# One of eight gathered columns moved to TensorE in two attention layers, and the carry partly moved to ScalarE

### What does this kernel compute?

```python
def attention(x, Wq, Wk, Wv, Wo):          # layer 1; layer 5 is alike
    q = (x @ Wq).reshape(N, HEADS, D); k = ...; v = ...
    scores = jnp.einsum('ehd,ehd->eh', q[dst], k[src]) * inv_sqrt_d
    m = segment_max(scores, dst)
    e = jnp.exp(scores - m[dst])
    denom = segment_sum(e, dst)
    msg = segment_sum(e[:, :, None] * v[src], dst)
    return x + (msg / maximum(denom, 1e-16)) @ Wo
h = relu(layernorm(x)); x = x + layer(h)   # around the layers
```

### What was edited?

In layers 1 and 5 `COLS` goes from 8 to 7, and the last column of slots is picked on TensorE: per group, five one-hot matrices made on VectorE (`onehot`) times three bf16 parts of the table, 15 matmuls in all (`spread_rows`), after which VectorE picks one of five ranges by a product and a reduce (`choose`). In layer 5 the sum over slots moves from a VectorE reduce (`block_sums`) to eight matmuls with the identity, as layer 0 already does. In all three attention layers the carry's first step (`carry_in`) moves to ScalarE; the mask of the carry's factor (`carry_same`) becomes a term added ahead of the exponent (`carry_clip`), and the product with `valid` (`filled`) becomes a lower bound on the maximum in `less_max`.

```diff
-COLS = (0, R, R - PEC, R - PEC, R - PEC, R)
+COLS = (0, R - 1, R - PEC, R - PEC, R - PEC, R - 1)
...
+                def onehot(b, due):
+                    dve.wait_ge(s_lo[b], due)
+                    for k in range(LO):
+                        last = v.tensor_scalar(oh_a[:, k, :], lo_row_a[b][:, :], colid[:, k:k + 1], None, ALU.is_equal)
+                    last.then_inc(s_onehot, 1)
+                def choose(g, b, o):
+                    n = (l - 1) * G + g + 1
+                    dve.wait_ge(s_pg, (l - 1) * (G + 1) + g + 1)
+                    onehot((b + 1) % RING, o * 16 + 16 * ((l - 1) * (G + 1) // RING + (b + 1) // RING + 1))
+                    v.tensor_tensor(chosen_a[l], spread_a[l],
+                                    hi_sel_a[:, bass.ds(g, 1), :].rearrange("p g a -> p (g a)").unsqueeze(2).to_broadcast([P, HI, f]), ALU.mult).then_inc(s_chosen, 1)
+                    dve.wait_ge(s_chosen, n)
+                    v.tensor_reduce(rows[b][:, (R - 1) * f:R * f], chosen_a[l].rearrange("p a c -> p c a"), AX.X, ALU.add).then_inc(s_sel, 1)
+                    dve.wait_ge(s_sel, n)
...
                 def products(g, u, b, o):
...
-                        if not (isinstance(g, int) and g == 0 and a == 1):
-                            dve.wait_ge(s_part, n - 1 - G)
+                        choose(g, b, o)
+                        if l == 1 and not (isinstance(g, int) and g == 0):
+                            dve.wait_ge(s_part, g)
                         dve.wait_ge(s_q, n)
...
                 def less_max(g, u):
-                    v.tensor_tensor(dif[:, :, :], sc_of[u][:, :, :], stat[:, H:2 * H].unsqueeze(1).to_broadcast([P, R, H]), ALU.subtract).then_inc(s_dif, 1)
+                    v.scalar_tensor_tensor(dif[:, :, :], stat[:, H:2 * H].unsqueeze(1).to_broadcast([P, R, H]), LOW, sc_of[u][:, :, :], ALU.max, ALU.subtract).then_inc(s_dif, 1)
...
-                def filled(g):
-                    if l == 0:
-                        return
                     dve.wait_ge(s_exp, a * G + g + 1)
-                    v.tensor_tensor(ex[:, :, :], ex[:, :, :], slots(valid[:, bass.ds(g, 1), :]), ALU.mult).then_inc(s_ev, 1)
...
                 def weighted(g, u, b):
-                    full = wprod[u] if l == 0 else prod
+                    full = wprod[u if l == 0 else 1]
...
+                    if l == 5:
+                        dve.wait_ge(s_sums, G + g)
...
-                    v.tensor_reduce(part[:, 0:pf], prod[:, 0:R * pf].rearrange("p (r c) -> p c r", c=pf), AX.X, ALU.add).then_inc(s_part, 1)
+                    if l == 1:
+                        v.tensor_reduce(part[:, 0:pf], prod[:, 0:R * pf].rearrange("p (r c) -> p c r", c=pf), AX.X, ALU.add).then_inc(s_part, 1)
...
-                def carry_in(g):
-                    v.tensor_scalar(penr[:, :], same[0:H, bass.ds(g * P, P)], -1.0, BIG, ALU.add, ALU.mult).then_inc(s_penr, 1)
-                    v.tensor_copy(runmax[:, 0:1], runmax[:, P:P + 1]).then_inc(s_carry, 1)
...
-                    v.tensor_scalar(dd[:, 1, :], dd[:, 1, :], 0.0, None, ALU.min).then_inc(s_dd, 1)
-                def carry_same(g):
-                    dve.wait_ge(s_ww, a * G + g + 1)
-                    v.tensor_tensor(ww[:, 1, :], ww[:, 1, :], same[0:H, bass.ds(g * P, P)], ALU.mult).then_inc(s_w0, 1)
+                    v.scalar_tensor_tensor(dd[:, 1, :], dd[:, 1, :], 0.0, penr[:, :], ALU.min, ALU.add).then_inc(s_dd, 1)
...
                 def inward(g, u):
...
-                    if l:
-                        pe.wait_ge(s_part, n - G)
+                    if l == 1:
+                        pe.wait_ge(s_part, g + 1)
                         tr(bank[0][0:pf, 0:P], part[:, 0:pf], ident[:, :])
...
-                    if l == 0:
+                    if l != 1:
                         pe.wait_ge(s_wv, n)
                         for r in range(R):
-                            last = mm(num_of[u][:, 0:P], wprod[u][:, r * P:(r + 1) * P], ident[:, :], start=(r == 0), stop=(r == R - 1))
+                            last = mm(num_of[u][:, 0:P], wprod[1 if l else u][:, r * P:(r + 1) * P], ident[:, :], start=(r == 0), stop=(r == R - 1))
...
+                def spread_rows(g):
+                    pe.wait_ge(s_onehot, (l - 1) * (G + 1) + g + 1)
+                    if not (isinstance(g, int) and g == 0):
+                        pe.wait_ge(s_chosen, (l - 1) * G + g)
+                    table = xparts_a[l].rearrange("p k (a t) f -> p k t a f", t=LO)
+                    for k in range(LO):
+                        for part_x in range(3):
+                            last = mm(spread_a[l], oh_a[:, k, :], table[:, part_x, k, :, :],
+                                      start=(k == 0 and part_x == 0), stop=(k == LO - 1 and part_x == 2))
+                    last.then_inc(s_pg, 1)
                 def ask(g, u, o):
                     if l:
                         query(g, u, o)
+                        spread_rows(g)
...
+                def carry_in(g):                                   # on ScalarE
+                    if not (isinstance(g, int) and g == 0):
+                        act.wait_ge(s_dd, 3 * (a * G + g))
+                    cp(penr[:, :], same[0:H, bass.ds(g * P, P)], ACT.Identity, bias=less_big[:, 0:1], scale=BIG).then_inc(s_penr, 1)
+                    cp(runmax[:, 0:1], runmax[:, P:P + 1], ACT.Copy).then_inc(s_carry, 1)
...
                 def body(g, u, o):
                     exps(g)
                     carries(g - 1)
+                    carry_in(g)
                     outs(g - 2, u, o - 1)
                     spread(g - 1)
```

More of the change, by code:

```diff
@@ L46 @@
 SLOTS = NB * R + P * R
-COLS = (0, R, R - PEC, R - PEC, R - PEC, R)
+COLS = (0, R - 1, R - PEC, R - PEC, R - PEC, R - 1)
+LOW = -1.0e20
 TABW = F + H
@@ L194, in build @@
         idx_c = sb("idx_c", [P, G + RING, R], I32)
-        valid = sb("valid", [P, G, R])
         pen = sb("pen", [P, G, R])
@@ L231, in build @@
         part = carve2(P)
+        num1_end = carve2(NT * F)
         sc2 = carve2(R * H).rearrange("p (r h) -> p r h", h=H)
@@ L254, in build @@
         used = prod[:, 0:G * R].rearrange("p (g j) -> p g j", j=R)
+        less_big = sb("less_big", [H, 1])
+        hi_sel_a = sb("hi_sel_a", [P, G, HI], BF)
+        lo_ha = sb("lo_ha", [G, P], HF)
+        GF = {1: 2 * F, 5: F}
+        xparts_a = {l: comb[:, 0:NT * f * 3 // 2].bitcast(BF).rearrange("p (k t f) -> p k t f", k=3, f=f) for l, f in GF.items()}
+        rest_a = {1: wide[:, 1600:3200].rearrange("p (t f) -> p t f", f=2 * F), 5: num1_end.rearrange("p (t f) -> p t f", f=F)}
+        oh_a = comb[:, 2400:2400 + LO * 64].bitcast(BF).rearrange("p (k s) -> p k s", k=LO)
+        chosen_a = {l: comb[:, 2720:2720 + HI * f].rearrange("p (a c) -> p a c", c=f) for l, f in GF.items()}
+        spread_a = {l: bank[7][:, 0:HI * f].rearrange("p (a c) -> p a c", c=f) for l, f in GF.items()}
+        lo_row_a = [comb[:, 3040 + b * 64:3040 + (b + 1) * 64].bitcast(HF) for b in range(RING)]
+        s_loa = sem("s_loa"); s_load_a = sem("s_load_a")
         s_lod = sem("s_lod"); s_lo = [sem(f"s_lo{b}") for b in range(RING)]; s_loh = sem("s_loh")
@@ L450, in fetch_lo @@
                     if not (isinstance(g, int) and g < RING):
[L451 to L454, removed]
+                        sp.wait_ge(s_onehot, (l - 1) * (G + 1) + g + 1 - RING)
+                    elif l > 1:
+                        sp.wait_ge(s_onehot, (l - 1) * (G + 1))
+                    k, row, src = (P, lo_row_a[b], "lo_a") if l in ATT else (PEC * P, lo_row[b], "lo")
+                    sp.dma_start(row[:, :], D[src].rearrange("(a n) -> a n", a=1)[:, bass.ds(g * k, k)].to_broadcast([P, k])).then_inc(s_lo[b], 16)
                 if l not in ATT:
@@ L489, in blocks_out, with step @@
                 sp.wait_ge(s_tabw, tabw[l])
+                if l == 1:
+                    sp.wait_ge(s_load_a, 32)
                 for g in range(4):
+                    fetch_lo(g, g % RING)
                     fetch(g, g % 2, g // 2)
+                fetch_lo(4, 0)
                 store(0, 0, 0)
[L493 to L499, removed]
+                def step(g, b, u, o):
+                    fetch_lo(g + 4, b)
+                    fetch(g + 3, 1 - u, o + (3 + u) // 2)
+                    store(g, u, o)
+                for g in range(1, 4):
+                    step(g, g % RING, g % 2, g // 2)
+                with sp.Fori(0, (G - 7) // RING) as i:
+                    for m in range(RING):
+                        step(RING * i + 4 + m, m, m % 2, 2 * i + 2 + m // 2)
                 for g in range(G - 3, G):
@@ L522, in _ @@
                     load_loc()
+                    sp.wait_ge(s_loa, 1)
+                    sp.dma_start(D["lo_a"][0:G * P].rearrange("(g n) -> g n", g=G), lo_ha[:, :]).then_inc(s_load_a, 16)
+                    sp.dma_start(D["lo_a"][G * P:].rearrange("(a n) -> a n", a=1), zero[0:1, 0:P // 2].bitcast(HF)).then_inc(s_load_a, 16)
                     sp.wait_ge(s_loh, 1)
```

(100 more changed lines are left out.)

### What does the profiler show before the change?

How to read it: one execution, slowest core, us unless ns; L and a number is a source line. 1 busy time by engine, 2 the same in 40 slices (tenths; PEclk the granted TensorE clock), 3 DMA queues, 4 the chain that set the end, 5 groups by cost and what they waited for, 6 DMA issues and landing times.

```text
span 8983.5 us, 200411 instructions
## 1 busy us (share of the span) xinstructions
PE 5441.6 (61%) x65725; PEld 4520.2 (50%) x65725; DVE 5822.3 (65%) x21317; ACT 2437.4 (27%) x5374; POOL 6002.5 (67%) x6293
## 2 busy tenths in 40 slices
PE   3766656666658833333358886888868886333332
PEld 2666655565646621111147775777757775111111
DVE  8666655555569955555546664666646664788886
ACT  0222212222212210010025553555535553011110
POOL 2777767777732147777757775777757775677775
PEclk9998556656568855555578887888878887555555
DMA  1100020000021111111111111111111111111111
GB/s 58 46 2 2 2 27 16 16 16 16 16 49 45 45 46 30 30 30 30 30 21 24 24 24 20 24 24 24 24 20 24 24 24 25 32 26 26 26 26 27
DMA packets 484019, 234.23 MB, mean 26 GB/s; under 512 B 277194, under 2 KB 464180, under 8 KB 480979
## 3 DMA queue, kind: packets, MB, share of 16 engines
q0 software_dynamic: 200736, 110.14, 8.3%
q1 hardware_dynamic: 283224, 123.39, 5.7%
HBM read 162.38 MB, written 70.62 MB: 26 GB/s over the span
## 4 chain that ended last, share of the span: by engine, by line
POOL 42%; issue 16%; PE 2%; DVE 2%; DMA 1%; ACT 0%; POOLq 0%; SPq 0%; DVEq 0%; ACTq 0%
POOL rows L612 41%; POOL comb L622 1%; DMA rows<-d_tab,idx_st 1%; PE bank L1589 0%; PE bank L1591 0%; PE bank L1503 0%; PE bank L1418 0%; PE bank L1507 0%; DVE conv L1047 0%; POOLq L570 0%; PE bank L1407 0%; POOLq L324 0%; ACT ww L1661 0%; DVE conv L980 0%; PE bank L1550 0%
## 5 line engine op out<-in xcount | busy, mean ns | idle before, releaser
L612 POOL DMA_INDIRECT rows<-d_tab,idx_st x4182 | 3968.2, 949 | 1550.3 <-issue 1264.6
L1719 ACT ACTIVATE conv<-bank 128x512 f32<-128x512 f32 x1476 | 1371.4, 1082 | 953.7 <-PE bank L1527 904.5
L1550 PE MATMUL bank<-comb 128*128 128x160 bf16 x11160 | 1092.4, 271 | 226.5 <-DVE comb L1237 201.3
L587 POOL DMA_INDIRECT d_sorted<-row_st,pos_st x984 | 946.9, 962 | 337.8 <-issue 303.7
L1550 PEld LDWEIGHTS bank<-comb 128*128 128x128 bf16 x11160 | 1008.5, 116 | 273.7 <-DVE comb L1237 192.2
L1243 DVE TENSOR_TENSOR conv<-rows,bank 128x1024 f32<-128x1024 f32 x369 | 450.8, 1222 | 954.8 <-DMA rows<-d_tab,idx_st 954.7
L1450 PE MATMUL bank<-ww,sel 4*128 4x256 f32 x738 | 395.6, 631 | 1049.7 <-DVE ww L1077 1049.1
L587 POOL DMA_INDIRECT d_slots<-pay_st,pos_st x784 | 760.3, 970 | 250.3 <-issue 248.4
L1527 PE MATMUL bank<-fill,conv 32*128 32x64 f32 x23616 | 758.4, 276 | 207.8 <-DVE conv L1243 158.8
L1527 PEld LDWEIGHTS bank<-fill,conv 32*128 32x128 f32 x23616 | 709.2, 189 | 235.7 <-issue 206.3
L1375 PE MATMUL bank<-conv 128*128 128x25 f32 x3536 | 825.7, 350 | 0.0
(11 more groups left out here) (295 smaller groups left out, 11108.9 us busy)
## 6 DMA issues: line engine op xcount, KB each, us to landing
rows<-d_tab,idx_st POOLq DMA_INDIRECT x4182
comb<-d_lo SPq DMA_DIRECT2D x372, 64.0 KB
d_sorted<-comb SPq DMA_DIRECT2D x16, 1107.0 KB
rows<-d_sorted SPq DMA_DIRECT2D x123, 144.0 KB, 2.1
d_blk<-conv SPq DMA_DIRECT2D x246, 66.0 KB
d_sorted<-row_st,pos_st POOLq DMA_INDIRECT x984, 2.1
d_slots<-pay_st,pos_st POOLq DMA_INDIRECT x784, 2.1
window<-d_q SPq DMA_DIRECT2D x123, 64.0 KB
```

The source lines that it names most:

```text
L587: pool.indirect_dma_start(out=D["sorted" if k else "slots0"], out_offset=bass.IndirectOffsetOnAxis(ap=pos_st[u][:, j:j + 1], axis=0), in_= ...
L612: pool.indirect_dma_start(out=rows[b][:, r * f:(r + 1) * f], out_offset=None, in_=D[f"tab{l}"], in_offset=bass.IndirectOffsetOnAxis(ap=idx ...
L1550: last = mm(spread_x[:, j, :, :], oh[:, k, j * P:(j + 1) * P], xparts[:, part, :, :].rearrange("p (a k) f -> p k a f", k=LO)[:, k, :, :], ...
L1719: last = cp(view[:, i, :, :, :], bank[4 + i][:, :].rearrange("p (j b k) -> p j b k", j=R, k=16), ACT.Copy)
```

### How fast was the old version?

| what | before |
|---|---|
| share of the span: PE, DVE, ACT, POOL busy | 61%, 65%, 27%, 67% |
| chain that ended last: POOL, issue | 42%, 16% |
| gathers of rows (L612), all layers | 4182, 3968.2 us busy |
| granted TensorE clock in layers 1 and 5 | 0.50 |
| layer 5: a 128x128 f32 transpose of the statistics on PE (L1440) | 421 ns |
| layer 0: carry's first step on VectorE (L1052, L1053) | 192 and 134 ns |
| layer 0: carry mask on VectorE (L1077) | 285 ns |
| layer 1: valid product on VectorE (L1021) | 200 ns |

### What was expected?

The prediction took GpSimd's gathers to set the pace in layers 1 and 5 and VectorE in layer 0; 8973 - 140 - 125 - 45 + 10 = 8673 us, range 8590 to 8820 us.

### What happened to the run time?

Run time went down by 3.7%.

The changed kernel takes 8640.09 us (median of 4 runs, 8637.68 to 8641.98) against 8972.44 us of the kernel before on the same chip: a ratio of 0.9629, 95% interval 0.9612 to 0.9646. The profiled execution has a span of 8635.9 us against 8983.5 us, 347.6 us less.

A forecast was written before the change was run, and what follows sets the result against it.

The forecast's parts named there:

- Layer 1, 140 us forecast: Second attention layer: one gather less per group saves 140 us, of 154 us at best, staying near GpSimd's pace.
- Layer 5, 125 us forecast: Last attention layer: one gather less per group saves 125 us, of 154 us at best; VectorE needs about 8.0 us.
- Layer 0, 45 us forecast: First attention layer, paced by VectorE: 0.6 us less work a group saves 45 us, of up to 75 us.
- Preparing tables and indices, a cost of 10 us forecast: Preparing tables and one-hot indices for the pick gives back about 10 us.
- The way to the slower side: Clock stays 0.50: layer 5 a TensorE chain of 10.7 us a group, layer 1 gains nothing; about 9060 us; slower: 0.08.

### Why the forecast of 8673 us came out near 8640 us

The main cause is the one forecast: in layers 1 and 5 GpSimd's gathers set the pace, at 1.26 us each from start to start, and a group of 128 blocks needs seven instead of eight. With the eighth gather put back into the changed kernel, into a buffer that nobody reads, the two layers went from 1075 and 1073 us to 1223 and 1227 us, which were 1222 and 1229 us before the change, and the kernel from a ratio of 0.963 to the one before up to 0.997. The forecast range, 8590 to 8820 us, held the time. The four terms of the forecast fared differently; their measured sizes are differences of the two profiles.

- **Layer 1, 140 us forecast, 147 us measured.** Near in size: one gather less in 123 groups was worth 154 us at best, and the forecast took 14 us off because TensorE now does the 15 matmuls of the picked column ahead of the matmul that spreads the carry's factors (`rescale`, L1494). That delay is there in the trace, but GpSimd waited for nobody in this layer, so it did not set the pace. The timeline of layer 1 after shows it in two groups that follow each other (start us, duration us, engine, line, instruction, [idle before <- what ended it]; the first line begins within the 15 matmuls, so it has 8 of them):

```profile
3799.60 2.34 PE L1525 MATMUL bank<-comb 128*128 128x320 bf16 x8
...
3801.87 1.22 PE L1494 MATMUL bank<-ww,sel 4*128 4x256 f32 x2
3803.12 0.37 ACT L1733 ACTIVATE conv<-bank 32x256 f32<-32x256 f32 x1 [2.73 <-PE bank L1494]
3803.53 0.28 DVE L1142 TENSOR_TENSOR conv<-bank,conv 32x128 f32<-32x128 f32 x1 [1.78 <-ACT conv L1733]
...
3806.49 3.88 PE L1525 MATMUL bank<-comb 128*128 128x320 bf16 x15
...
3810.30 0.69 PE L1494 MATMUL bank<-ww,sel 4*128 4x256 f32 x2
...
3811.43 0.28 DVE L1142 TENSOR_TENSOR conv<-bank,conv 32x128 f32<-32x128 f32 x1 [0.23 <-ACT conv L1733]
```

  In the first group the 15 matmuls end late, the rescale takes 1.22 us (the granted clock is 0.50 there), and VectorE stands 1.78 us; in the second the rescale takes 0.69 us (clock 1.00), and it stands 0.23 us. Over 3600 to 3900 us these waits are 39.5 us, 1.16 us a group, and they fit into the time that VectorE would else have waited for the gathers, of which 8.4 us (0.25 us a group) are left: with one gather fewer still, layer 1 only went from 8.81 to 8.66 us a group. The 15 matmuls are not the only thing that makes the rescale late. They stand behind the queries in program order, and for these TensorE waits until the window of node rows has landed, 1.35 us a group over 3600 to 3900 us:

```profile
L1472 PE MATMUL bank<-window,spread_q 128*128 128x32 f32 x68 | 21.0, 401 | 45.9 <-DMA window<-d_q 45.9
```

  No run takes the two apart.

- **Layer 5, 125 us forecast, 155 us measured.** This was the step that missed most: it took almost 30 us off the 154 us for TensorE as a possible limit, which at a granted clock of 0.50 throughout was to have 9.4 us of work a group and 1.3 us through ScalarE and VectorE behind it. TensorE is busy 71% of a group of 8.80 us, about 6.2 us, with a granted clock of 0.78 where it was 0.50. The eight slot sums (the sum over the slots of a block, moved from VectorE to TensorE) took 3.3 us a group, as forecast (eight times 0.42 us); what came out shorter are the matmuls that were there before (3.1 us a group, now about 1.5) and the 15 new ones, 1.4 us on the mean and 1.20 us in a group where the clock was 1.00. The Trainium skill, page "TensorE: Matmul & The Clock Gate", section "What's actually happening", says that the throttled clock is the default and that activity releases it; the trace agrees, with 0.50 at 31% busy before and 0.78 at 71% after. VectorE hardly waits for what comes through TensorE in this layer, 0.3 us in 300 (L1142). Its waits from 7900 to 8200 us after:

```profile
DVE conv L1049 <- DVE rows L1018: 7.1, 34, 0.2
DVE conv L1142 <- ACT conv L1733: 0.3, 2, 0.2
DVE conv L1049 <- DMA rows<-d_tab,idx_st: 0.2, 1, 0.2
```

  What is close to the limit there is VectorE itself, which the forecast held to have room (8.0 us of 8.77). It is busy 8.22 us, and short gaps between its instructions, 19.9 us in 300 or 0.58 us a group, fill the rest: with one gather fewer still the layer takes 8.76 us a group. So the gain hung on two further parts of the change. With the slot sums put back on VectorE layer 5 took 1286 us, more than before the change, and with the carry's first step and mask put back on VectorE 1121 us.

- **Layer 0, 45 us forecast, 37 us measured, for a partly wrong reason.** Putting the carry's first step and mask back on VectorE returned the layer to 581 us, so VectorE's work was the pace, as said. The three instructions taken off it last 0.61 us together, 75 us in 123 groups, and the forecast put down what it expected to lose of that to TensorE. The trace shows VectorE waiting only 4.4 us in 67 groups for factors that come through it, about 8 us in the layer. Most of the rest is that VectorE's records overlap: in 300 us of layer 0 before, their durations add up to about 340 us, so 0.61 us of durations taken out is less than that in time. The clip that took up the mask also grew, from 215 to 279 ns. VectorE's busy time fell from 4.57 to 4.19 us a group, and its idle time rose by 0.08 us.

- **Preparing tables and indices, a cost of 10 us forecast.** The stretch ahead of layer 1 grew by 4.9 us, that ahead of layer 5 not at all.

Most of the errors went the same way: layers 1 and 5 gave 37 us more than said and the preparation cost less, and only layer 0 gave 8 us less. So the total missed by 33 us, about as much as layer 5 alone. The way to the slower side, TensorE at 0.50 throughout with about 9060 us, did not come about: with the eight sums and the 15 matmuls added to each group of layer 5 the clock stood at 0.78, and with the sums put back on VectorE at 0.55.

### What carries over to other kernels?

Where one engine issues at a fixed rate per item and waits for nobody, the gain of dropping an item is its period times the count, if every other engine's group fits the new period; check each, with the gaps between its instructions and not with its busy time alone (VectorE was full at 8.22 us busy of 8.80). Here the pieces had to come together. With the slot sums of layer 5 put back on VectorE, the dropped gather and the work that replaces it cost layer 5 58 us instead of gaining any (1286.4 us against 1228.5). With the eighth gather put back, all the rest bought 31 us (8952.0 us against 8983.2), about what layer 0 gave. Once the next engine's group is as long as the period, a further item dropped buys almost nothing (0.16 and 0.03 us a group in layers 1 and 5 here, instead of 1.26).

### What was not expected of the hardware?

The price of a gather was the same for rows of two lengths: GpSimd's mean is 954 ns in layer 1, where a row has 64 floats, and 952 ns in layer 5, where it has 32. By groups of lines of the kernel after, 3274 to 4330 us and 7480 to 8560 us:

```profile
L635 POOL DMA_INDIRECT rows<-d_tab,idx_st x835 | 796.5, 954 | 254.5 <-issue 254.5
```
```profile
L635 POOL DMA_INDIRECT rows<-d_tab,idx_st x857 | 815.8, 952 | 261.2 <-issue 261.2
```

The Trainium skill, page "Perfetto Trace Analysis", section "DMA Instruction — SWDGE (GPSIMD)", says that such a record ends when GpSimd has generated the descriptors, and not when the data has moved. The trace agrees. In the kernel with the eighth gather put back, whose rows go to a buffer of their own, the record of that gather ends at 3703.95 us, and VectorE's product that waits for it to land starts 1.54 us later (start us, duration us, engine, line, instruction, [idle before <- what ended it]):

```profile
3703.01 0.94 POOL L636 DMA_INDIRECT spare<-d_tab,idx_st  x1 [0.30 <-issue]
3705.49 0.42 DVE L1047 TENSOR_TENSOR conv<-rows,bank 128x256 f32<-128x256 f32 x1 [2.98 <-DMA spare<-d_tab,idx_st]
```

The DMA engines are busy only 18 to 19% in layers 1 and 5 of the changed kernel, while GpSimd sets the pace.

TensorE's clock differed from group to group within layer 1: the same rescale took 1.22 us in one group and 0.69 us in the next, with a granted clock of 0.50 in the first stretch and 1.00 in the second. So the mean of 0.66 over 300 us stands for a mixture of 1.2 and 2.4 GHz.
